# Moving the low half of a recurrent state from GpSimd to VectorE, splitting a block of matmuls around another, and reordering some filler matmuls

## Chip, cores and metric

The kernel runs on one core of one Trainium2 chip, as one launch. The metric is the device time of one execution in microseconds (us); smaller is better. The times shown are medians of several executions, and the profile is of one more execution of the same program.

## What is computed

Four layers follow each other on a tensor `x` of 8 sequences, 512 tokens and 256 channels, each with a residual sum `x = x + layer(x)`. The first becomes a per-channel factor. The second is a mixture of experts (one shared gated unit of width 512 and eight experts of width 256, two of them chosen for each token). The last two are recurrent over the 512 tokens, and they set the order of everything:

```python
# third layer: an LSTM over the tokens, state h and c of 8 x 256
A = xW[t] + h @ Wh                      # four gates: i, f, o, g
c = sigmoid(A_f) * c + sigmoid(A_i) * tanh(A_g)
h = sigmoid(A_o) * tanh(c)
# fourth layer: a second recurrence ("the scan") over the LSTM's output z, state s of 8 x 256
gate = sigmoid(s @ Wh2.T + z[t] @ Wz.T + b)
s = tanh(s * leak + gate * z[t])
```

## The kernel before

**Tiles.** Channels lie on the 128 partitions, in two tiles (`KD = 2`); a token step has 8 columns, one for each sequence. Every float32 operand of a matmul is split into a float16 "high" part and a float16 "low" part (what the high part leaves out), and three of the four products are summed. So a state that comes fresh out of a step is written twice: `h_both` holds the LSTM's state and `s_both` the scan's, each with a high and a low half.

**Steps.** One loop variable `s` runs over the steps of the LSTM, and every engine's program is unrolled over it. In step `s` the LSTM does token `s`, the scan does token `s - 11` (`LAG`), and the mixture of experts of later tokens is worked off in between. The experts work in chunks of 16 tokens (32 chunks), so the order of work repeats every 16 steps. For chunk `c`, `v = s + 23 - 16c` counts the chunk's own steps.

**TensorE in one step**, in program order: the low weights of f and of i, g against the high half of `h`; the high weights of f, then of i, g (`f_done`, `ig_done`); in every eighth step the scan's inputs for the next 8 tokens (`scan_inputs`, 14 matmuls of 64 columns); the scan's low weights; one filler piece (not in a step with scan inputs); the two tiles of gate o, which wait until f has been summed because they share its bank; the scan's high weights, which wait for the low half of `s_both` (`s_lo_ready`); and then all other filler pieces of that step. Filler pieces are `up` and `down` (the experts' two matmuls), `gate` (the LSTM's input projection), `turn` and `router`. The table `PIECES` says at which `v` a piece is due, and `ORDER` sorts the pieces of one step by kind: `gate` comes first. The first gate tile of a chunk (`v == 20`) waits for `x2_low`, which GpSimd writes.

**VectorE in one step**: `early` work (sums of expert outputs, low parts, z); the sum of f (L750 on `fo_ps`); the sum of i and g (L750 on `ig_ps`); `late` work; the products of the cell (`parts`, L767); the sum of o (L750 on `fo_ps` again); the new cell (L773); the scan's sum (L778); one piece of routing; the new `h`, high half first (L788, and as float32 L790); the scan's link (L795); the low half of `h` (L801).

**ScalarE in one step**: a gelu that is due (L475), the scan's new state twice, as the high half of `s_both` (L484) and as float32 `s_hist` (L485), the second gelu (L477), in every eighth step the high part of z (L498), then the tanh of i, g, f (L517), of o (L521), of the cell (L524) and of the scan's gate (L527).

**GpSimd in one step**: in some steps one big subtraction or sum that waits for the low half of `h` of that step and so runs at the start of the next one: `x_lo` of a new chunk (L407, 256 columns), `x_lo` of the LSTM's input (L414), `z_lo` (L420), the output `y` (L426), each of 128 columns. Once per chunk a power (L431, `exp_neg`). Then, in every step: the low half of the scan's state (L438), the leaked state (L440) and its sum with z (L397). All three of them have two inputs in SBUF.

Of the kernel before, what the change touches and what calls it, by code (L numbers as in the profile page):

```python
# [12 lines left out]
P = 128  # L13
# [28 lines left out]
def base(c):  # L42
# [8 lines left out]
    1: [("up", 1, 0)],  # L51
    2: [("up", 1, 1)],
    3: [("up", 1, 2), ("up", 1, 3), ("up", 2, 0), ("up", 2, 1, 0)],
    4: [("up", 2, 1, 1), ("down", 0, 0)],
# [20 lines left out]
ORDER = {"gate": 0, "up": 1, "down": 2, "turn": 3, "router": 4}  # L75
# [37 lines left out]
def build(nc, x, cond, vec_cols, L0_W1, L0_W2, router_W, router_b, w1, w3, w2, W1e, W2e,  # L113
          Wx, Wh, bias_rows, L3_W, out):
    with ExitStack() as ctx:
# [230 lines left out]
        def _(pool):  # L346
# [52 lines left out]
            for s in range(BEGIN, END + 1):  # L399
# [35 lines left out]
                if 0 <= scan < T - 1:  # L435
                    was = s_hist[:, scan // PART % 2, :, scan % PART, :]
                    pool.wait_ge(s_hist_ready, scan + 1)
                    pool.tensor_tensor(s_both[:, (scan + 1) % 2, :, 1, :], was, s_both[:, (scan + 1) % 2, :, 0, :], ALU.subtract)\  # L438
                        .then_inc(s_lo_ready, 1)
                    pool.tensor_tensor(leaked[:, :, :], was, leak[:, :, :], ALU.mult).then_inc(leaked_ready, 1)  # L440
                    add_leaked(scan + 1)

        @block.scalar
        def _(act):
# [43 lines left out]
            for s in range(BEGIN, END + 1):  # L488
# [5 lines left out]
                p = part_at(s, Z_AFTER)  # L494
                if p is not None:
                    wait(act, scan_in_done, p)
                    act.wait_ge(z_ready, p + 1)
                    act.activation(z_p[0][:, :, :], z_of[p % 2], ACT.Copy).then_inc(z_high, 1)  # L498
# [15 lines left out]
                if 0 <= s < T:  # L514
                    now, then = cell_gates[:, s % 2], cell_gates[:, (s + 1) % 2]
                    act.wait_ge(ig_summed, s + 1)
                    act.activation(now[:, 0:3 * HB], gate_sums[:, s % 2, 0:3 * HB], ACT.Tanh, scale=0.5 / SCALE)\  # L517
                       .then_inc(igf_act, 1)
                if 0 <= s < T:
# [11 lines left out]
        def _(dve):  # L531
# [221 lines left out]
            for s in range(BEGIN, END + 1):  # L753
                scan = s - LAG
                early(s)
                if 0 <= s < T:
# [3 lines left out]
                    summed(slice(2 * HB, 3 * HB), fo_ps[half], slice(0, 2), s).then_inc(f_summed, 1)  # L760
                    dve.wait_ge(ig_done, s + 1)
# [43 lines left out]
        def _(pe):  # L805
# [44 lines left out]
            def scan_inputs(p):  # L850
                if p == 0:
                    pe.wait_ge(w_low, len(SPLITS))
                pe.wait_ge(z_split, p + 1)
                wait(pe, s_summed, PART * p)
                for o in range(KD):
                    add(scan_ps[:, 0, o, :], bias_parts[:, :], pick_tok[:, 4 * KD + o], start=(o == 0))
                    for k in range(KD):
                        ins = add_split(scan_ps[:, 0, o, :], [w[:, KD + k, P * o:P * (o + 1)] for w in leak_p],
                                        [a[:, k] for a in z_p])
                ins.then_inc(scan_in_done, 1)  # L860
# [60 lines left out]
            def fill_pieces(s):  # L921
                pieces = [(ORDER[piece[0]], c, piece) for c, v in live(s) for piece in PIECES.get(v, [])]
                return sorted(pieces, key=lambda one: one[0])
# [14 lines left out]
            for s in range(BEGIN, END + 1):  # L938
# [28 lines left out]
                if p is not None:  # L967
                    scan_inputs(p)
                if 0 <= scan < T:
                    s_at = scan % PART * B  # L970
                    pe.wait_ge(s_hi_ready, scan + 1)
                    for o in range(KD):
                        for k in range(KD):
                            add(scan_ps[:, 0, o, s_at:s_at + B], leak_p[1][:, k, P * o:P * (o + 1)],
                                s_both[:, scan % 2, k, 0, :])
                pieces = fill_pieces(s)
                if 0 <= s < T:
# [8 lines left out]
                    ins.then_inc(o_done, 1)  # L986
                if 0 <= scan < T:
# [54 lines left out]
```

## Time and profile before

| what | value |
|---|---|
| median of 3 runs | 1266.42 us (1265.16 to 1266.99) |
| the profiled execution | 1264.71 us, of which its span is 1262.9 us |
| busy share of the span | TensorE 94%, its weight loads 87%, VectorE 87%, ScalarE 60%, GpSimd 41% |
| granted TensorE clock, mean | 0.966 |
| chain of waits, share of the span | TensorE 60%, VectorE 20%, GpSimd 8%, ScalarE 5%, issue 5%, DMA 1% |

The profiled execution's time has 1.8 us outside its span, and it lies 1.7 us under the median of the other three. A busy share is an average; what a change is worth is read from single steps. The length of a step can be read as the distance between two consecutive instructions of L788, the write of the high half of `h`.

### The profile page before, as it was taken

The numbers are of one execution on the slowest core, as the hardware profiler recorded it, in microseconds if no ns is written. First come the engines' busy times: TensorE is split into PE (matmuls) and PEld (weight loads), VectorE is DVE, ScalarE is ACT, GpSimd is POOL, SyncE is SP. The second block draws the span as 40 slices with busy tenths as digits, with TensorE's granted clock in tenths as the row PEclk, the third lists the DMA queues.
The fourth block names the chain that finished last, engine by engine and source line by source line (L and its number), as shares of the span: only waits on it lengthen the run. The fifth ranks groups of instructions, "written<-read, shape, count | busy, mean of one in ns | idle before, by whom it ended". The sixth has DMA issues, their size and how long they took to land.

```text
span 1262.9 us, 78858 instructions
## 1 busy us (share of the span) xinstructions
PE 1192.3 (94%) x31764; PEld 1103.6 (87%) x31764; DVE 1105.0 (87%) x6769; ACT 758.5 (60%) x3844; POOL 512.1 (41%) x1813
## 2 busy tenths in 40 slices
PE   4799999999999999999999999999999999999963
PEld 4689999999999999999999999999999999999862
DVE  5889999999999999999999999999999999999763
ACT  3556666666666666666666666666666666666543
POOL 3114444443444444344444434444443444443333
PEclk8999999999999999999999999999999999999755
DMA  9000000000000000000000000000000000000000
GB/s 302 7 7 11 13 8 11 13 12 10 13 12 9 10 13 12 11 12 12 9 11 13 12 11 12 13 11 8 12 13 10 12 12 9 6 9 9 6 6 8
DMA packets 34622, 22.44 MB, mean 18 GB/s; under 512 B 19280, under 2 KB 33232, under 8 KB 34256
## 3 DMA queue, kind: packets, MB, share of 16 engines
q1 hardware_dynamic: 33024, 17.31, 4.9%
q8 instruction: 249, 4.08, 1.4%
q14 instruction: 117, 0.96, 0.3%
q10 hardware_dynamic: 1232, 0.10, 0.1%
HBM read 13.20 MB, written 4.19 MB: 14 GB/s over the span
## 4 chain that ended last, share of the span: by engine, by line
PE 60%; DVE 20%; POOL 8%; ACT 5%; issue 5%; DMA 1%; POOLq 0%; ACTq 0%; DVEq 0%
PE up_ps L826 14%; PE ig_ps L826 14%; PE fo_ps L826 14%; PE tok_ps L826 12%; PE scan_ps L826 7%; DVE gate_sums L750 5%; POOL exp_neg L431 3%; ACT cell_gates L521 2%; DVE parts L767 2%; DVE hid_hi L663 2%; DVE h L790 2%; DVE moe_sum L649 2%; DVE s_links L795 1%; DVE h_both L801 1%; ACT tanh_c L524 1%
## 5 line engine op out<-in xcount | busy, mean ns | idle before, releaser
L826 PE MATMUL fo_ps<-h_both,Wh_lo 128*128 128x8 f16 x4096 | 255.7, 168 | 20.7 <-DVE h_both L788 15.4
L826 PEld LDWEIGHTS fo_ps<-h_both,Wh_lo 128*128 128x128 f16 x4096 | 185.6, 97 | 83.0 <-DVE h_both L788 44.9
L438 POOL TENSOR_TENSOR s_both<-s_hist,s_both 128x16 f16<-128x16 f32 x511 | 111.5, 218 | 351.8 <-ACT s_hist L485 351.8
L826 PE MATMUL fo_ps<-h_both,Wh_hi 128*128 128x16 f16 x4096 | 250.7, 169 | 0.9
L750 DVE TENSOR_REDUCE gate_sums<-fo_ps 128x16 f32<-128x32 f32 x1024 | 192.3, 188 | 45.1 <-PE fo_ps L826 39.7
L521 ACT ACTIVATE cell_gates<-gate_sums 128x16 f32<-128x16 f32 x512 | 110.5, 216 | 195.7 <-DVE gate_sums L750 195.7
L517 ACT ACTIVATE cell_gates<-gate_sums 128x48 f32<-128x48 f32 x512 | 124.4, 243 | 147.0 <-DVE gate_sums L750 146.5
L826 PE MATMUL up_ps<-x_hi,W1e_hi 128*128 128x128 f16 x1024 | 193.2, 219 | 3.6 <-DVE hid_hi L663 3.1
L826 PE MATMUL up_ps<-x_lo,W1e_hi 128*128 128x128 f16 x1024 | 193.5, 219 | 0.0
L826 PE MATMUL up_ps<-x_hi,W1e_lo 128*128 128x128 f16 x1024 | 193.3, 219 | 0.0
L484 ACT ACTIVATE s_both<-s_links 128x16 f16<-128x16 f32 x511 | 117.4, 230 | 104.2 <-DVE s_links L795 94.4
L826 PEld LDWEIGHTS fo_ps<-h_both,Wh_hi 128*128 128x128 f16 x4096 | 175.1, 96 | 2.3 <-DVE h_both L801 1.4
L826 PE MATMUL ig_ps<-h_both,Wh_hi 128*128 128x16 f16 x4096 | 176.5, 169 | 0.0
L826 PE MATMUL ig_ps<-h_both,Wh_lo 128*128 128x8 f16 x4096 | 175.0, 166 | 0.0
L397 POOL TENSOR_TENSOR s_add<-s_add,leaked 128x16 f32<-128x16 f32 x512 | 126.6, 247 | 74.1 <-POOL leaked L440 1.3
L826 PE MATMUL tok_ps<-W2e_hi,hid_hi 128*128 128x256 f16 x512 | 139.5, 273 | 4.7 <-DVE hid_lo L674 3.6
L826 PE MATMUL tok_ps<-W2e_lo,hid_hi 128*128 128x256 f16 x512 | 139.7, 273 | 0.0
L826 PE MATMUL tok_ps<-W2e_hi,hid_lo 128*128 128x256 f16 x512 | 139.7, 273 | 0.0
L826 PEld LDWEIGHTS ig_ps<-h_both,Wh_lo 128*128 128x128 f16 x4096 | 139.0, 96 | 0.0
L826 PEld LDWEIGHTS ig_ps<-h_both,Wh_hi 128*128 128x128 f16 x4096 | 138.9, 96 | 0.0
L826 PE MATMUL scan_ps<-s_both,leakW_lo 128*128 128x8 f16 x2048 | 124.2, 166 | 10.9 <-ACT s_both L484 10.9
L674 DVE TENSOR_TENSOR hid_lo<-hid,hid_hi 128x256 f16<-128x256 f32 x320 | 134.2, 420 | 0.0
(164 smaller groups left out, 4549.0 us busy)
## 6 DMA issues: line engine op xcount, KB each, us to landing
x_in<-x_dram SPq DMA_DIRECT2D x32, 128.0 KB, 3.2
out_dram<-y SPq DMA_DIRECT2D x64, 64.0 KB, 2.0
W1e_sb<-W1e_dram SPq DMA_DIRECT2D x4, 512.0 KB, 9.2
W2e_sb<-W2e_dram SPq DMA_DIRECT2D x4, 512.0 KB, 8.8
w_sb<-w_dram SPq DMA_DIRECT2D x3, 512.0 KB, 8.4
Wx_sb<-Wx_dram SPq DMA_DIRECT2D x1, 1024.0 KB, 9.9
Wh_sb<-Wh_dram SPq DMA_DIRECT2D x1, 1024.0 KB, 11.1
gateW<-L_W_dram SPq DMA_DIRECT2D x2, 256.0 KB, 3.5
```

What stands on the lines that cost most here:

```text
L397: pool.tensor_tensor(add[:, :, :, 1], add[:, :, :, 0], leaked[:, :, :], ALU.add).then_inc(add_ready, 1)
L431: pool.tensor_tensor(exp_neg[:, :], euler[:, :], neg_logits[:, :], ALU.pow)\
L438: pool.tensor_tensor(s_both[:, (scan + 1) % 2, :, 1, :], was, s_both[:, (scan + 1) % 2, :, 0, :], ALU.subtract)\
L484: act.activation(s_both[:, (scan + 1) % 2, :, 0, :], s_pre, ACT.Tanh, scale=0.5).then_inc(s_hi_ready, 1)
L517: act.activation(now[:, 0:3 * HB], gate_sums[:, s % 2, 0:3 * HB], ACT.Tanh, scale=0.5 / SCALE)\
L521: act.activation(now[:, 4 * HB:5 * HB], gate_sums[:, s % 2, 3 * HB:4 * HB], ACT.Tanh, scale=0.5 / SCALE)
L649: ins = dve.scalar_tensor_tensor(out=moe_sum[:, :], in0=got, scalar=combine[:, c % 2, q - SHARED:q - SHARED + 1], in1=moe_sum[:, :], op0=A ...
L663: return dve.scalar_tensor_tensor(out=to[:, (UNITS * c + q) % 3], in0=glu_tmp[:, q, :], scalar=0.5 / SCALE ** 2, in1=up_ps[q][:, 2:4, :].r ...
L674: dve.tensor_tensor(hid_p[1][:, r], hid[:, r], hid_p[0][:, r], ALU.subtract).then_inc(hid_ready, 1)
L750: return dve.tensor_reduce(gate_sums[:, s % 2, to].rearrange("p (j b) -> p j b", b=B), ps[:, :, tiles, at:at + B].rearrange("p a j b -> p ...
L767: dve.scalar_tensor_tensor(out=parts[:, :, :], in0=pairs[:, :, 0:HB], scalar=1.0, in1=pairs[:, :, HB:2 * HB], op0=ALU.add, op1=ALU.mult)\
L826: return mm(to, w, a, start=start, stop=True, skip_group_check=True)
```

## The change

The low half of the scan's state is no longer subtracted by GpSimd but by VectorE, between the sum of f and the sum of i, g. The scan's inputs are issued in two halves, one output tile ahead of gate o and one behind it, and in such a step the scan's low weights follow behind. The high part of z is computed by ScalarE behind the tanh of i, g, f instead of ahead of it. The first gate tiles of a chunk are sorted behind `up` and `down` in their step, and some `up` pieces are due one step earlier.

```diff
-    1: [("up", 1, 0)],
-    2: [("up", 1, 1)],
-    3: [("up", 1, 2), ("up", 1, 3), ("up", 2, 0), ("up", 2, 1, 0)],
-    4: [("up", 2, 1, 1), ("down", 0, 0)],
+    1: [("up", 1, 0), ("up", 1, 1, 0)],
+    2: [("up", 1, 1, 1), ("up", 1, 2, 0)],
+    3: [("up", 1, 2, 1), ("up", 1, 3), ("up", 2, 0), ("up", 2, 1)],
+    4: [("down", 0, 0)],
...
-ORDER = {"gate": 0, "up": 1, "down": 2, "turn": 3, "router": 4}
+ORDER = {"gate": 0, "up": 1, "down": 2, "first gate": 3, "turn": 4, "router": 5}
...
                     pool.wait_ge(s_hist_ready, scan + 1)
-                    pool.tensor_tensor(s_both[:, (scan + 1) % 2, :, 1, :], was, s_both[:, (scan + 1) % 2, :, 0, :], ALU.subtract)\
-                        .then_inc(s_lo_ready, 1)
                     pool.tensor_tensor(leaked[:, :, :], was, leak[:, :, :], ALU.mult).then_inc(leaked_ready, 1)
...
-                p = part_at(s, Z_AFTER)
-                if p is not None:
-                    wait(act, scan_in_done, p)
-                    act.wait_ge(z_ready, p + 1)
-                    act.activation(z_p[0][:, :, :], z_of[p % 2], ACT.Copy).then_inc(z_high, 1)
...
                     act.activation(now[:, 0:3 * HB], gate_sums[:, s % 2, 0:3 * HB], ACT.Tanh, scale=0.5 / SCALE)\
                        .then_inc(igf_act, 1)
+                p = part_at(s, Z_AFTER)
+                if p is not None:
+                    wait(act, scan_in_done, p)
+                    act.wait_ge(z_ready, p + 1)
+                    act.activation(z_p[0][:, :, :], z_of[p % 2], ACT.Copy).then_inc(z_high, 1)
...
                     summed(slice(2 * HB, 3 * HB), fo_ps[half], slice(0, 2), s).then_inc(f_summed, 1)
+                if 0 <= scan - 1 < T - 1:
+                    dve.wait_ge(s_hist_ready, scan)
+                    dve.tensor_tensor(s_both[:, scan % 2, :, 1, :],
+                                      s_hist[:, (scan - 1) // PART % 2, :, (scan - 1) % PART, :],
+                                      s_both[:, scan % 2, :, 0, :], ALU.subtract).then_inc(s_lo_ready, 1)
+                if 0 <= s < T:
                     dve.wait_ge(ig_done, s + 1)
                     summed(slice(0, 2 * HB), ig_ps[half], slice(0, 4), s).then_inc(ig_summed, 1)
...
-            def scan_inputs(p):
-                if p == 0:
-                    pe.wait_ge(w_low, len(SPLITS))
-                pe.wait_ge(z_split, p + 1)
-                wait(pe, s_summed, PART * p)
-                for o in range(KD):
-                    add(scan_ps[:, 0, o, :], bias_parts[:, :], pick_tok[:, 4 * KD + o], start=(o == 0))
...
+            def scan_inputs(p, o):
+                if o == 0:
+                    if p == 0:
+                        pe.wait_ge(w_low, len(SPLITS))
+                    pe.wait_ge(z_split, p + 1)
+                    wait(pe, s_summed, PART * p)
+                add(scan_ps[:, 0, o, :], bias_parts[:, :], pick_tok[:, 4 * KD + o], start=(o == 0))
...
-                pieces = [(ORDER[piece[0]], c, piece) for c, v in live(s) for piece in PIECES.get(v, [])]
+                pieces = [(ORDER["first gate" if v == 20 else piece[0]], c, piece)
+                          for c, v in live(s) for piece in PIECES.get(v, [])]
...
+                if p is not None:
+                    scan_inputs(p, 0)
+                elif 0 <= scan < T:
+                    scan_low()
                 if 0 <= s < T:
                     if p is None:
                         fill(pieces[:1])
...
+                if p is not None:
+                    scan_inputs(p, 1)
+                    scan_low()
                 if 0 <= scan < T:
                     pe.wait_ge(s_lo_ready, scan + 1)
```

## Rows read from the trace of the kernel before

**Rows 1.** Windows view, one stretch: busy us (instructions) of PE, PEld, DVE, ACT, POOL; clock.

```profile
600.00:800.00 200.00, 197.64 (x5404) 184.14 (x5403) 182.59 (x1137) 123.95 (x642) 87.70 (x307) 1.00 0.05 11
```

**Rows 2.** Timeline, VectorE: starts of seven steps (start us, us, instruction).

```profile
640.91 0.17 DVE L788 SCALAR_TENSOR_TENSOR h_both<-cell_gates,tanh_c 128x16 f16<-128x16 f32 x1
...
645.67 0.17 DVE L788 SCALAR_TENSOR_TENSOR h_both<-cell_gates,tanh_c 128x16 f16<-128x16 f32 x1
...
647.95 0.18 DVE L788 SCALAR_TENSOR_TENSOR h_both<-cell_gates,tanh_c 128x16 f16<-128x16 f32 x1 [0.18 <-ACT tanh_c L524]
...
652.71 0.17 DVE L788 SCALAR_TENSOR_TENSOR h_both<-cell_gates,tanh_c 128x16 f16<-128x16 f32 x1
...
655.20 0.17 DVE L788 SCALAR_TENSOR_TENSOR h_both<-cell_gates,tanh_c 128x16 f16<-128x16 f32 x1
...
657.52 0.17 DVE L788 SCALAR_TENSOR_TENSOR h_both<-cell_gates,tanh_c 128x16 f16<-128x16 f32 x1
...
659.77 0.17 DVE L788 SCALAR_TENSOR_TENSOR h_both<-cell_gates,tanh_c 128x16 f16<-128x16 f32 x1
```

**Rows 3.** Timeline of the step from 659.77: VectorE, then ScalarE, then GpSimd.

```profile
660.08 0.16 DVE L801 TENSOR_TENSOR h_both<-h,h_both 128x16 f16<-128x16 f32 x1
660.16 0.48 DVE L649 SCALAR_TENSOR_TENSOR moe_sum<-tok_ps,combine,moe_sum 128x256 f32<-128x256 f32 x1
660.60 0.19 DVE L750 TENSOR_REDUCE gate_sums<-fo_ps 128x16 f32<-128x32 f32 x1
660.79 0.23 DVE L750 TENSOR_REDUCE gate_sums<-ig_ps 128x32 f32<-128x64 f32 x1
660.94 0.42 DVE L674 TENSOR_TENSOR hid_lo<-hid,hid_hi 128x256 f16<-128x256 f32 x1
661.33 0.19 DVE L767 SCALAR_TENSOR_TENSOR parts<-cell_gates 128x32 f32<-128x32 f32 x1
661.44 0.18 DVE L750 TENSOR_REDUCE gate_sums<-fo_ps 128x16 f32<-128x32 f32 x1
661.55 0.17 DVE L773 SCALAR_TENSOR_TENSOR cell_gates<-parts 128x16 f32<-128x16 f32 x1
...
660.33 0.22 ACT L485 ACTIVATE s_hist<-s_links 128x16 f32<-128x16 f32 x1
...
660.63 0.22 POOL L438 TENSOR_TENSOR s_both<-s_hist,s_both 128x16 f16<-128x16 f32 x1 [1.48 <-ACT s_hist L485]
```

**Rows 4.** Timeline of the step from 640.91: GpSimd, then TensorE.

```profile
641.52 0.48 POOL L414 TENSOR_TENSOR x_lo<-x2T,x_hi 128x128 f16<-128x128 f32 x1 [1.24 <-DVE h_both L801]
...
642.05 0.20 PE L826 MATMUL ig_ps<-pick_tok,bias_parts 128*128 128x64 bf16 x1
```

**Rows 5.** Timeline of the step from 647.95: TensorE, VectorE, GpSimd.

```profile
649.60 0.26 PE L826 MATMUL scan_ps<-s_both,leakW_hi 128*128 128x16 f16 x4 [0.16 <-POOL s_both L438]
...
649.51 0.26 DVE L767 SCALAR_TENSOR_TENSOR parts<-cell_gates 128x32 f32<-128x32 f32 x1
...
649.51 0.22 POOL L440 TENSOR_TENSOR leaked<-s_hist,leak 128x16 f32<-128x16 f32 x1
```

**Rows 6.** Waits view, ScalarE: engine and line, what it waited for, us in total, times, longest.

```profile
ACT cell_gates L521 <- DVE gate_sums L750: 195.7, 512, 0.8
```

**Rows 7.** Timeline of two more steps: GpSimd's big operations, and VectorE beside the first.

```profile
673.86 0.67 POOL L407 TENSOR_TENSOR x_lo<-x1T,x_hi 128x256 f16<-128x256 f32 x1 [1.24 <-DVE h_both L801]
...
674.08 0.19 DVE L750 TENSOR_REDUCE gate_sums<-fo_ps 128x16 f32<-128x32 f32 x1
...
646.31 0.54 POOL L426 TENSOR_TENSOR y<-s_add,s_hist 128x128 f32<-128x128 f32 x1 [1.30 <-DVE h_both L801]
```

**Rows 8.** Timeline around us 1052: a VectorE operation that starts inside a big GpSimd one.

```profile
1052.04 0.52 POOL L426 TENSOR_TENSOR y<-s_add,s_hist 128x128 f32<-128x128 f32 x1 [1.59 <-ACT s_hist L485]
...
1052.31 0.53 DVE L674 TENSOR_TENSOR hid_lo<-hid,hid_hi 128x256 f16<-128x256 f32 x1
1052.76 0.20 DVE L767 SCALAR_TENSOR_TENSOR parts<-cell_gates 128x32 f32<-128x32 f32 x1
```

More of the change, by code:

```diff
@@ L848, in gate_tile @@
                     ins.then_inc(inputs_done, 1)
-            def scan_inputs(p):
-                if p == 0:
-                    pe.wait_ge(w_low, len(SPLITS))
-                pe.wait_ge(z_split, p + 1)
-                wait(pe, s_summed, PART * p)
-                for o in range(KD):
-                    add(scan_ps[:, 0, o, :], bias_parts[:, :], pick_tok[:, 4 * KD + o], start=(o == 0))
[L857 to L860, printed above, removed]
+            def scan_inputs(p, o):
[5 more added lines that the diff above has]
+                add(scan_ps[:, 0, o, :], bias_parts[:, :], pick_tok[:, 4 * KD + o], start=(o == 0))
+                for k in range(KD):
+                    ins = add_split(scan_ps[:, 0, o, :], [w[:, KD + k, P * o:P * (o + 1)] for w in leak_p],
+                                    [a[:, k] for a in z_p])
+                if o == KD - 1:
+                    ins.then_inc(scan_in_done, 1)
             def up(c, q, part, only=None):
@@ L966, in _, with scan_low @@
                 p = part_at(s, SCAN_INPUTS_AFTER)
[L967 to L970, printed above, removed]
+                def scan_low():
                     pe.wait_ge(s_hi_ready, scan + 1)
@@ L975, in _ @@
                                 s_both[:, scan % 2, k, 0, :])
+                s_at = scan % PART * B
                 pieces = fill_pieces(s)
+                if p is not None:
+                    scan_inputs(p, 0)
+                elif 0 <= scan < T:
+                    scan_low()
                 if 0 <= s < T:
```

## The prediction

> **What bounds the kernel.** The table comes first: TensorE is busy for 94% of the span and VectorE for 87%, but no share says what one edit is worth. The windows view of 200 us in the middle has TensorE busy for 197.6 us at full granted clock (1.00, the 2.4 GHz level) [rows 1]: its program has hardly a gap there, and VectorE has some 9% free. So two loops of nearly the same length run side by side: the LSTM's own (write h, matmuls, sums, tanh, cell, tanh, write h) and TensorE's program of one step.
>
> Next the timeline, which I cut into steps at the writes of h. A step that nothing disturbs takes 659.77 - 657.52 = 2.25 us [rows 2]. Some steps of the period of 16 take longer, the same ones in each period: the two from 640.91 take 4.76 together, 0.26 over two normal ones; the two from 647.95 take 4.76, again 0.26 too much; the one from 655.20, a step with scan inputs, takes 2.32, so 0.07 too much. These three places, not the average, are what there is to win.
>
> **What stands in the three places.** In the step from 640.91 TensorE's next instruction behind the scan's low weights is the first gate tile, and it starts at 642.05, 0.05 after GpSimd's x_lo ended (641.52 + 0.48) [rows 4]. That is 1.14 us into the step, while the sum of i, g, which needs all matmuls in front, starts 1.02 into a step (660.79 - 659.77) [rows 3]: TensorE stood still for at least 0.12. What it lost it lacks behind, and the next step starts late. In the step from 647.95 the scan's high weights start at 649.60, after a wait for GpSimd's low half of s [rows 5]: the power of that chunk had held GpSimd. The same step has a second loss: parts took 0.26 there against 0.19 in a normal step [rows 3, 5], and GpSimd's leaked started in the same hundredth. In the step from 655.20 gate o stands behind 14 input matmuls, and the sum of o comes late.
>
> **The edits, one by one.**
>
> *First gate tiles at the end, up pieces earlier.* At v = 20 the first piece is now down(0, 0), whose operands VectorE writes before the sum of f; the gates come last, when x_lo is long there. Three up matmuls leave the overfull step v = 4 for v = 1; TensorE's order passes no DMA queue. I take all of 0.26 per chunk; the lower bound is the 0.12 of idle time.
>
> *Low half of s on VectorE, seen from TensorE.* The scan's high weights no longer wait behind GpSimd's power. What is late next is leaked and its sum with z; VectorE's link needs that only after the new h, just ahead of L801, which stands 0.31 into the next step [rows 3]. I take 0.26 per chunk (lower bound: the 0.16 that the wait shows).
>
> *Scan inputs on both sides of o.* Two such steps per chunk, at most 0.07 each. In one of them (v = 10) gate, up and down pieces fill TensorE, and o waits for the sum of f; what is saved ahead of o is then missing behind it. I take 0.07 once, bounds 0 and 0.14.
>
> *High part of z behind the tanh of i, g, f.* Nothing: ScalarE waits for the sum of o in all 512 steps, 195.7 us in total, 0.38 on average [rows 6], and the copy goes into that gap. Behind it stand the tanh of o and of the cell; without that cover, a delay as long as the gap would cost 64 times 0.38, 24 us. GpSimd, which uses the copy, waits for the low half of the next h anyway.
>
> Sum of the gains: 0.59 per chunk. Of 32 chunks the first lie before the scan's first token, so 30 count: 17.7 us. In the 11 steps after the LSTM's end the scan runs alone, and there the low half is on the path: GpSimd starts 0.08 after s_hist and takes 0.22 (660.55, 660.63) [rows 3], the same subtraction on VectorE 0.16 (L801) plus some 0.04; 0.1 each, 1.1 us.
>
> *The price on VectorE.* The subtraction stands between two sums, and the second one leads to h. In the normal step they start 0.19 apart [rows 3], because TensorE needs that long between them. The first occupies VectorE for 0.11, as the same form does ahead of the cell (661.44 to 661.55); a subtraction of this form lets the next one start after 0.08 (660.08 to 660.16). 0.11 + 0.08 = 0.19: it fits to the hundredth. Its input is there: s_hist ends at 660.55, the subtraction could start at 660.71. Behind it in VectorE's queue stand the sum of i, g and with it the whole step, so each 0.01 that doesn't fit costs 5 us over 511 steps. I take 0. Bounds: nothing, and 0.04 if the first sum holds VectorE as long as the sum of i, g does (660.79 to 660.94, 0.15).
>
> For VectorE's small operations the Trainium skill (Perfetto Trace Analysis, Optimizing Scalar/DVE Operations) gives a fixed part of about 125 ns with a PSUM source and about 60 ns with SBUF. By that, an estimate, 0.125 + 0.033 and 0.060 + 0.017 make 0.235 instead of 0.19, 23 us over 511 steps, and the change would lose. The row of the same sum ahead of the cell (0.11) speaks against it.
>
> *The price against GpSimd.* Parts, with two inputs in SBUF, lost 0.07 when a small GpSimd operation of two inputs started with it [rows 5]. The subtraction has two inputs in SBUF as well. In a normal step GpSimd's leaked will start where L438 does now, at 660.63, and the subtraction at 660.71, 0.08 later: just clear, 0; bound 0.07. In the other seven steps of the period a big GpSimd operation is still running there. How long that one blocks, one place shows: L674 started 0.27 into y (0.52 long), took 0.53 instead of 0.42, and the next instruction came 0.45 after it instead of 0.39 [rows 3, 8]. So it was held for 0.06 to 0.11; y lets go 0.14 to 0.19 before its end; I take 0.17. For x_lo of 256 columns: 673.86 + 0.67 - 0.17 = 674.36; the subtraction could have started at 674.08 + 0.11, and the sum of i, g comes at 674.44 instead of 674.27 [rows 7]: 0.17, once per chunk. For y: let go at 646.31 + 0.54 - 0.17 = 646.68 [rows 7]; this step began at 645.67 and TensorE 0.03 late (it is 2.28 long [rows 2]), so its sums would stand at 646.53 and 646.72, and the second moves to 646.76: 0.04, twice per chunk. z_lo and the other x_lo, 0.61 into the step and 0.48 long [rows 4], let go at 0.92, before the subtraction at 0.94: 0. Together 0.25 per chunk, 7.5 us. Bounds: 0, and 41 us if each blocks to its end (0.34, twice 0.21, four times 0.15).
>
> The Trainium skill (SBUF — State Buffer, SBUF: two separate sides) says that VectorE with two SBUF inputs and GpSimd share a port pair, which the first one holds for its whole instruction. That there is a hold, rows 5 and 8 show; that it lasts to the end, they don't (0.07 of an operation of 0.22).
>
> **Sum.** -17.7 - 1.1 + 7.5 = -11.3 us. The profiled execution took 1264.7 us, so 1253.4; it lies 1.7 under the median of the runs, so 1255 as a median. What this kernel's measurement can tell from no change is about 0.2%, 2.5 us.
>
> **Rivals** (as medians).
>
> *The subtraction meets no hold.* GpSimd has read what it needs before 0.94 in all steps. Then 7.5 us less: 1247.6. For it: the one place of rows 8 is one place. Against it: parts in rows 5. 0.25.
>
> *The stalls go elsewhere.* Each gain comes at its lower bound (0.12 + 0.16 + 0), 8.4 us, because TensorE's program is as full as rows 1 show, and the blocks cost their 7.5 us: 1264.4, no change. 0.14.
>
> *Slower: the subtraction doesn't fit between the sums.* One mechanism, in every step: f's sum holds VectorE for 0.15 and not 0.11, i, g comes 0.04 late, 20 us: 1275. It decides from 0.022 per step on, where it eats the 11.3 us. For it: VectorE has nothing left to 0.19. Against it: the row of o. The small-operation figures named above go with this case. 0.10.
>
> *Slower: blocks to the end of each GpSimd operation.* 41 us, and in normal steps 660.85 + 0.08 instead of 660.79, 0.14 in nine of 16 steps, 38 us: 1264.7 - 18.8 + 79 + 1.7 = 1327. Rows 5 and 8 contradict it. This is where the rule on the port pair, read to the letter, leads. 0.02.
>
> *No hold, and both input steps gain:* another 0.07 per chunk, 1245.5. 0.04.
>
> **Numbers.** The forecast, 1255 (1250 to 1260), has 0.45. Faster: 0.45 + 0.25 + 0.04 and 0.06 of the second rival, 0.80; within 0.2%: 0.07; slower: 0.10 + 0.02 and 0.01, 0.13. The range of 8 in 10 goes from 1244, under the first and the last rival, to 1267, over the second.
>
> **What would show it.** L801 stays 0.31 into a step. The subtraction starts some 0.94 into a normal step and takes 0.16, and the sum of i, g stays at 1.02; if it stands at 1.04 or later, the third rival holds. The pairs from 640.91 and 647.95 become two steps of 2.25 each, the steps with x_lo of a new chunk become about 2.42, those with y 0.04 longer than without. The wait of TensorE for the low half of s is gone except at the end. The prediction is wrong if the freed steps stay at 2.3 or more, or if the normal step isn't 2.25.

## The result

The changed kernel takes 1253.99 us (median of 4 runs, 1253.34 to 1254.64), the kernel before 1266.30: a ratio of 0.9904 (95% interval 0.9887 to 0.9921), 12.3 us less. The forecast was 1255, inside 1244 to 1267. The profiled execution took 1253.34 us, span 1251.5, against 1264.71 before; by its sum I had 1253.4.

The total is closer than its terms deserve. The holds (the time in which a running GpSimd operation keeps a VectorE operation waiting) were larger than I said, and two things that I hadn't counted made up for it. That is what most of the experiments are about.

**The profile after.** The page's table of engines (busy us, share, instructions) and the first line of its chain that ended last:

```profile
PE 1189.9 (95%) x31764; PEld 1098.4 (88%) x31764; DVE 1115.3 (89%) x7280; ACT 758.5 (61%) x3844; POOL 424.2 (34%) x1302
...
PE 80%; DVE 12%; ACT 4%; issue 3%; POOL 1%; DMA 0%; ACTq 0%; POOLq 0%; DVEq 0%
```

VectorE's share rose from 87 to 89%, GpSimd's fell from 41 to 34%, as the edit says. The chain is where the time shows: GpSimd had 8% of it and VectorE 20%, now they have 1% and 12%, and TensorE 80% instead of 60%. The windows view of the same 200 us as in [rows 1] agrees:

```profile
600.00:800.00 200.00, 199.38 (x5469) 185.27 (x5465) 185.71 (x1242) 126.26 (x654) 72.78 (x221) 1.00 0.05 11
```

TensorE is busy for 199.4 us of 200 instead of 197.6, at the same granted clock. The steps say where it gained. These are VectorE's writes of h in the timeline after, as in [rows 2], with L788 become L792:

```profile
642.84 0.18 DVE L792 SCALAR_TENSOR_TENSOR h_both<-cell_gates,tanh_c 128x16 f16<-128x16 f32 x1 [0.18 <-ACT tanh_c L522]
645.09 0.17 DVE L792 SCALAR_TENSOR_TENSOR h_both<-cell_gates,tanh_c 128x16 f16<-128x16 f32 x1
647.35 0.18 DVE L792 SCALAR_TENSOR_TENSOR h_both<-cell_gates,tanh_c 128x16 f16<-128x16 f32 x1
649.60 0.18 DVE L792 SCALAR_TENSOR_TENSOR h_both<-cell_gates,tanh_c 128x16 f16<-128x16 f32 x1
651.84 0.18 DVE L792 SCALAR_TENSOR_TENSOR h_both<-cell_gates,tanh_c 128x16 f16<-128x16 f32 x1
654.16 0.18 DVE L792 SCALAR_TENSOR_TENSOR h_both<-cell_gates,tanh_c 128x16 f16<-128x16 f32 x1
...
658.66 0.18 DVE L792 SCALAR_TENSOR_TENSOR h_both<-cell_gates,tanh_c 128x16 f16<-128x16 f32 x1
660.97 0.18 DVE L792 SCALAR_TENSOR_TENSOR h_both<-cell_gates,tanh_c 128x16 f16<-128x16 f32 x1
...
667.72 0.18 DVE L792 SCALAR_TENSOR_TENSOR h_both<-cell_gates,tanh_c 128x16 f16<-128x16 f32 x1
670.15 0.17 DVE L792 SCALAR_TENSOR_TENSOR h_both<-cell_gates,tanh_c 128x16 f16<-128x16 f32 x1
672.40 0.18 DVE L792 SCALAR_TENSOR_TENSOR h_both<-cell_gates,tanh_c 128x16 f16<-128x16 f32 x1
674.65 0.18 DVE L792 SCALAR_TENSOR_TENSOR h_both<-cell_gates,tanh_c 128x16 f16<-128x16 f32 x1
676.89 0.18 DVE L792 SCALAR_TENSOR_TENSOR h_both<-cell_gates,tanh_c 128x16 f16<-128x16 f32 x1
```

Both long pairs of [rows 2] are gone: the power's pair from 642.84 takes 2.25 + 2.26, that of the first gate tiles from 672.40 takes 2.25 + 2.24. Of the two input steps the one from 649.60 takes 2.24, but now the step behind it takes 2.32. Two other places have grown: 2.31 from 658.66 (GpSimd's `y`) and 2.43 from 667.72 (`x_lo` of a new chunk).

One period shows a pattern, the whole trace its size. The following table gives, for each profiled execution, the median distance between consecutive writes of h at each place of the period (steps 32 to 495, so 29 periods), in ns. A column with two places is their sum; the last column is the sum over all 16.

```
                         v=4,5   v=6    v=7,8   v=10    v=11   v=14   v=2         all 16
                         gates   y      power   inputs  next   y      inputs,x_lo
before                   4769    2276   4761    2318    2248   2245   2319        36664
after                    4497    2342   4510    2249    2318   2313   2440        36403
e1_only_low              4772    2339   4504    2319    2248   2321   2442        36683
e2_only_order            4549    2251   4781    2318    2248   2246   2319        36442
e3_only_inputs           4772    2275   4764    2246    2320   2248   2246        36606
e4_low_on_gpsimd         4551    2257   4787    2246    2321   2246   2246        36386
e5_x_lo_halves           4500    2343   4513    2250    2317   2329   2290        36306
e6_y_parts               4497    2274   4538    2246    2320   2246   2444        36301
e7_all_parts             4497    2275   4524    2246    2321   2246   2282        36119
e8_second_parts_later    4495    2279   4574    2248    2319   2250   2328        36297
e9_old_pieces            4558    2342   4505    2246    2317   2320   2440        36465
e10_z_high_back          4493    2338   4506    2248    2318   2318   2443        36404
e11_three_parts          4493    2276   4544    2248    2319   2244   2284        36136
e12_low_behind_ig        4523    2366   4550    2314    2249   2322   2258        36648
```

**Why two places grew.** Timeline after: the normal step from 665.47, then VectorE and GpSimd in the `y` step from 658.66 and in the `x_lo` step from 667.72:

```profile
665.47 0.18 DVE L792 SCALAR_TENSOR_TENSOR h_both<-cell_gates,tanh_c 128x16 f16<-128x16 f32 x1
665.78 0.16 DVE L805 TENSOR_TENSOR h_both<-h,h_both 128x16 f16<-128x16 f32 x1
666.30 0.19 DVE L748 TENSOR_REDUCE gate_sums<-fo_ps 128x16 f32<-128x32 f32 x1 [0.36 <-PE fo_ps L830]
666.41 0.17 DVE L761 TENSOR_TENSOR s_both<-s_hist,s_both 128x16 f16<-128x16 f32 x1
666.50 0.22 DVE L748 TENSOR_REDUCE gate_sums<-ig_ps 128x32 f32<-128x64 f32 x1
...
666.33 0.22 POOL L438 TENSOR_TENSOR leaked<-s_hist,leak 128x16 f32<-128x16 f32 x1 [1.43 <-ACT s_hist L483]
...
659.60 0.25 DVE L761 TENSOR_TENSOR s_both<-s_hist,s_both 128x16 f16<-128x16 f32 x1
659.77 0.21 DVE L748 TENSOR_REDUCE gate_sums<-ig_ps 128x32 f32<-128x64 f32 x1
...
659.30 0.52 POOL L426 TENSOR_TENSOR y<-s_add,s_hist 128x128 f32<-128x128 f32 x1 [1.21 <-DVE h_both L805]
...
668.65 0.38 DVE L761 TENSOR_TENSOR s_both<-s_hist,s_both 128x16 f16<-128x16 f32 x1
668.95 0.21 DVE L748 TENSOR_REDUCE gate_sums<-ig_ps 128x32 f32<-128x64 f32 x1
...
668.33 0.67 POOL L407 TENSOR_TENSOR x_lo<-x1T,x_hi 128x256 f16<-128x256 f32 x1 [1.41 <-DVE h_both L805]
```

In the normal step the subtraction starts 0.94 into the step, and the sum of i, g follows 0.09 later, at 1.03. In the `x_lo` step the sum follows 0.30 behind the subtraction. I take as the moment at which a held operation is let go the start of the next one, less the distance that the two have undisturbed: here 668.95 - 0.09 = 668.86, 0.14 before GpSimd's operation ended (668.33 + 0.67 = 669.00). In the `y` step the same sum gives 659.77 - 0.09 = 659.68, again 0.14 before the end at 659.82. In the normal step `leaked` ends at 666.55, and 0.14 before that is 666.41, just where the subtraction starts: nothing is lost, and nothing is to spare.

### The profile page after: what moved, and what is told of

Its sections match the earlier page's. It is cut to its first block, busy times and chain, and to the rows that moved or that the text cites. A ratio compares the mean times of both kernels' runs of the same rounds, so it can differ in the third digit from the quotient of the medians.

```text
span 1251.5 us, 78858 instructions
## 1 busy us (share of the span) xinstructions
PE 1189.9 (95%) x31764; PEld 1098.4 (88%) x31764; DVE 1115.3 (89%) x7280; ACT 758.5 (61%) x3844; POOL 424.2 (34%) x1302
## 4 chain that ended last, share of the span: by engine, by line
PE 80%; DVE 12%; ACT 4%; issue 3%; POOL 1%; DMA 0%; ACTq 0%; POOLq 0%; DVEq 0%
PE fo_ps L830 21%; PE ig_ps L830 18%; PE up_ps L830 18%; PE tok_ps L830 15%; PE scan_ps L830 8%; DVE gate_sums L748 3%; ACT cell_gates L519 2%; DVE moe_sum L647 1%; DVE parts L771 1%; ACT tanh_c L522 1%; DVE h_both L792 1%; DVE hid_hi L661 1%; DVE glu_tmp L654 1%; DVE s_both L761 1%; DVE h L794 1%
## 5 line engine op out<-in xcount | busy, mean ns | idle before, releaser
L438 POOL TENSOR_TENSOR leaked<-s_hist,leak 128x16 f32<-128x16 f32 x511 | 112.8, 221 | 395.3 <-ACT s_hist L483 395.3
L397 POOL TENSOR_TENSOR s_add<-s_add,leaked 128x16 f32<-128x16 f32 x512 | 147.2, 288 | 74.4 <-POOL leaked L438 1.7
```

The lines of the kernel that those rows point to most:

```text
L397: pool.tensor_tensor(add[:, :, :, 1], add[:, :, :, 0], leaked[:, :, :], ALU.add).then_inc(add_ready, 1)
```

## The experiments

Ratios are to the kernel before, measured in the same series, with 95% intervals. The changed kernel was timed only in the series of the result, where the kernel before took 1266.30 us; in the three series of the experiments it took 1264.66 to 1265.83. So differences between an experiment and the changed kernel are read from ratios and from the steps, and those of medians are rough by 1 to 2 us. The edits are shown in part; `...` stands for lines left out. The first four take the change apart.

**e1_only_low**: before, with only the low half moved to VectorE.

```diff
-                    pool.tensor_tensor(s_both[:, (scan + 1) % 2, :, 1, :], was, s_both[:, (scan + 1) % 2, :, 0, :], ALU.subtract)
...
+                    dve.tensor_tensor(s_both[:, scan % 2, :, 1, :],
...
```

> The kernel before with the low half of s on VectorE, all else as before. My theory: it frees the two steps around the power (0.26 per chunk, about 7.8 us, and about 1 us in the steps of the scan alone), and pays for GpSimd's big operations that hold the subtraction: 0.12 per chunk in the step with x_lo of a new chunk (half of its hold hides behind the late sum of o there), 0.07 in each of two steps with y, 0.02 with z: about 8.4 us. Sum: 1265 to 1268, no gain. Rival: this edit is where the gain is from (GpSimd's share of the chain of waits falls from 8% to 1%): 1257 or less.

1264.2 us, 0.9989 (0.9979 to 0.9998). The power's pair falls from 4761 to 4504 and the `x_lo` and `y` places rise by 123, 76 and 63: what this edit gains per chunk it pays back at three other places (16 steps: 36664 to 36683).

**e2_only_order**: before, with only the new table of pieces and the first gate tiles last in their step.

```diff
-ORDER = {"gate": 0, "up": 1, "down": 2, "turn": 3, "router": 4}
+ORDER = {"gate": 0, "up": 1, "down": 2, "first gate": 3, "turn": 4, "router": 5}
...
```

> The kernel before with the new table of pieces and the first gate tiles behind the others, all else as before. My theory: the two steps at v = 4 and 5 become normal, 0.27 per chunk, 8 us: 1258, and the power's two steps stay 0.26 too long. Rival: the waiting goes elsewhere, under 3 us.

1257.28 us, 0.9942 (0.9926 to 0.9959): by itself the largest part. The gates' pair falls by 220; 52 of it stay, because in the second of its steps GpSimd, which has the low half to write, comes to its last sum just as VectorE's `parts` starts.

**e3_only_inputs**: before, with the scan's inputs on both sides of o and the high part of z behind the tanh.

```diff
-                    scan_inputs(p)
+                    scan_inputs(p, 0)
...
+                if p is not None:
+                    scan_inputs(p, 1)
+                    scan_low()
...
```

> The kernel before with the scan's inputs on both sides of gate o and the high part of z behind the tanh of i, g, f. My theory: of the two steps with inputs per chunk the one at v = 2 becomes normal, the one at v = 10 gives its 0.07 to the next step because TensorE has no room: 2.2 us, 1264. Rival: both gain, 4.5 us, 1262. Second rival: the high part of z now delays the tanh of o, slower than 1266.

1262.96 us, 0.9982 (0.9973 to 0.9992). Each input step gains 72 or 73; behind v = 10 the next step loses the same 72, behind v = 2 nothing is lost. That is the split that I had forecast. This edit also moves the high part of z; e10 below shows that this part does nothing.

**e4_low_on_gpsimd**: the changed kernel, with the low half back on GpSimd.

```diff
+                    pool.tensor_tensor(s_both[:, (scan + 1) % 2, :, 1, :], was, s_both[:, (scan + 1) % 2, :, 0, :], ALU.subtract)
...
-                    dve.tensor_tensor(s_both[:, scan % 2, :, 1, :],
...
```

> The changed kernel with the low half of s back on GpSimd. My theory: both other edits add, 10 us: 1256, within 3 us of the changed kernel; the steps with x_lo, y and z have no late sum of i, g, and the power's two steps are 0.26 too long again. Rival: without the low half on VectorE most of the gain is lost, 1262 or more.

1256.59 us, 0.9930 (0.9913 to 0.9946): slower than the changed kernel by 2.6 us in the medians and 3.3 us by the ratios, whose intervals still overlap. By the steps the two are alike (36386 and 36403). The power's pair is back at 4787, and the timeline of its first step shows both reasons:

```profile
644.73 0.16 DVE L801 TENSOR_TENSOR h_both<-h,h_both 128x16 f16<-128x16 f32 x1
...
646.00 0.27 DVE L767 SCALAR_TENSOR_TENSOR parts<-cell_gates 128x32 f32<-128x32 f32 x1
646.19 0.18 DVE L750 TENSOR_REDUCE gate_sums<-fo_ps 128x16 f32<-128x32 f32 x1
...
644.21 1.65 POOL L431 TENSOR_TENSOR exp_neg<-euler,neg_logits 128x8 f32<-128x8 f32 x1
645.83 0.22 POOL L438 TENSOR_TENSOR s_both<-s_hist,s_both 128x16 f16<-128x16 f32 x1
646.00 0.22 POOL L440 TENSOR_TENSOR leaked<-s_hist,leak 128x16 f32<-128x16 f32 x1
```

The power delays the low half, and `leaked` then meets `parts`: the sum of o follows 0.19 behind `parts` instead of 0.11, so `parts` was let go at 646.08, 0.14 before `leaked` ended (646.22). What e4 loses is not in the steady steps. One part is the end, where the scan runs alone; VectorE's links in the timeline, first of after, then of before:

```profile
1229.58 0.23 DVE L799 TENSOR_TENSOR_SCAN s_links<-s_turn,s_add 128x32 f32<-128x32 f32 x1
...
1231.25 0.23 DVE L799 TENSOR_TENSOR_SCAN s_links<-s_turn,s_add 128x32 f32<-128x32 f32 x1 [0.30 <-ACT s_turn L525]
```

```profile
1239.96 0.23 DVE L795 TENSOR_TENSOR_SCAN s_links<-s_turn,s_add 128x32 f32<-128x32 f32 x1
...
1241.72 0.23 DVE L795 TENSOR_TENSOR_SCAN s_links<-s_turn,s_add 128x32 f32<-128x32 f32 x1 [0.30 <-ACT s_turn L527]
```

1.67 per step instead of 1.76, some 1 us over 11 steps. Another 1 us is told under what I had not expected. The rest isn't accounted for: in the profiled executions it stands ahead of the first write of h (62.0 and 60.3 us), which varies by more than that from trace to trace whatever was edited.

The next ones test the hold: if it depends on when a GpSimd operation ends, shorter operations must free the subtraction.

**e5_x_lo_halves**: the changed kernel, `x_lo` of a new chunk in two halves of 128 columns.

```diff
-                        pool.tensor_tensor(x1_p[1][:, c % 2], x1T[:, c % 3], x1_p[0][:, c % 2], ALU.subtract)
+                        for k in range(KD):
+                            ins = pool.tensor_tensor(x1_p[1][:, c % 2, k], x1T[:, c % 3, k], x1_p[0][:, c % 2, k],
+                                                     ALU.subtract)
...
```

> The changed kernel with x_lo of a new chunk as two GpSimd operations of 128 columns instead of one of 256, at the same place. My theory: GpSimd blocks VectorE only until shortly before the end of the operation that runs; the first half lets go before the subtraction is due, and the subtraction gets in before the second. So the sum of i, g in that step goes from 1.25 back to about 1.05, the step from 2.44 to 2.26, 5 us in all: 1249. Rival: any GpSimd work on SBUF at that time slows VectorE, however it is cut, or the subtraction waits for something else (its input, its own engine): nothing changes, 1254.

1250.43 us, 0.9888 (0.9870 to 0.9906). Timeline of that step, VectorE and GpSimd:

```profile
667.73 0.17 DVE L763 TENSOR_TENSOR s_both<-s_hist,s_both 128x16 f16<-128x16 f32 x1
667.82 0.23 DVE L750 TENSOR_REDUCE gate_sums<-ig_ps 128x32 f32<-128x64 f32 x1
...
668.58 0.21 DVE L779 SCALAR_TENSOR_TENSOR cell_gates<-parts 128x16 f32<-128x16 f32 x1
668.72 0.18 DVE L784 TENSOR_REDUCE s_sums<-scan_ps 128x16 f32<-128x32 f32 x1
...
667.40 0.81 POOL L408 TENSOR_TENSOR x_lo<-x1T,x_hi 128x128 f16<-128x128 f32 x2 [1.41 <-DVE h_both L807]
...
668.54 0.23 POOL L397 TENSOR_TENSOR s_add<-s_add,leaked 128x16 f32<-128x16 f32 x1
```

The subtraction is free: 0.17, and the sum follows 0.09 behind it. The step falls from 2440 to 2290 and not to normal, because two operations end later than one (0.81 after the start, not 0.67), and GpSimd's sum now starts 0.04 ahead of the cell: the cell takes 0.21 instead of 0.17, and the next sum follows 0.14 behind its start and not 0.09.

**e6_y_parts**: the changed kernel, `y` in two parts of 48 and 16 columns per channel tile.

```diff
+                    for at in (slice(0, 48), slice(48, PTOK)):
+                        ins = pool.tensor_tensor(y[:, p % 2].rearrange("p k t b -> p k (t b)")[:, :, at],
+                                                 z_of[p % 2][:, :, at],
...
```

> The changed kernel with y as two GpSimd operations, 48 and 16 token columns of each half, instead of one. My theory: the two steps with y per chunk lose their 0.07 (2.31 to 2.25, and 2.34 to 2.28), 4 us: 1250. Rival: nothing changes, or GpSimd's longer work makes another step late.

1251.22 us, 0.9890 (0.9873 to 0.9908). Both `y` steps are free again (2274 and 2246, as before), but GpSimd reaches the power later, so the power's pair loses 28 to the same meeting of GpSimd's sum and the cell as in e5; that is the second half of the rival named above.

**e7_all_parts**: e5 and e6 together, and `z_lo` in the same two parts.

```diff
+                    for at in (slice(0, 48), slice(48, PTOK)):
+                        ins = pool.tensor_tensor(z_p[1][:, :, at], z_of[p % 2][:, :, at], z_p[0][:, :, at], ALU.subtract)
...
```

> The changed kernel with x_lo in two halves, and y and z_lo in two parts of 48 and 16 token columns each. My theory: the prices add, 5 + 4 + 1 us: 1244. Rival: the longer GpSimd work (one more operation in each of five steps) pushes the leaked state's sum into the products of the cell, and less than half of it comes.

1248.06 us, 0.9863 (0.9843 to 0.9884): 36119 per period, 284 less than the changed kernel, and its interval lies below that of the changed kernel: with e11, the fastest version found, but not the 1244 that I had forecast. What is left of the holds stands in two steps, 2279 (v = 7) and 2282 (v = 2), where the cell is late as in e5.

**e8_second_parts_later**: as e7, with the second part behind `leaked` instead of ahead of it.

```diff
                     pool.tensor_tensor(leaked[:, :, :], was, leak[:, :, :], ALU.mult).then_inc(leaked_ready, 1)
+                for to, one, other, op, done in second:
+                    pool.tensor_tensor(to, one, other, op).then_inc(done, 1)
...
```

> As the run with all big GpSimd operations in two parts, but with the second part between the leaked state and its sum instead of right behind the first. My theory, that what counts is only which GpSimd operation starts just ahead of a VectorE operation with two SBUF inputs: the sum with z no longer starts in the last 0.05 us before the cell's update in the step after the power and in the step with x_lo, so these two go from 2.28 to 2.25; 2 us less, 1246. Rival within it: VectorE's hid_lo (two SBUF inputs) stands where the second parts of y and z_lo come, so they start late and hold the products of the cell by up to 0.05 in four steps: no gain, 1248 to 1252. Rival against it: nothing moves.

1251.96 us, 0.9900 (0.9883 to 0.9916), slower than e7 by the steps (36297 per period against 36119) and at the end of the range of the first rival, though by another meeting than the one named there. The power's first step is normal, but now the second parts push GpSimd's sum onto `parts`, as the timeline of the `x_lo` step shows:

```profile
669.64 0.27 DVE L781 SCALAR_TENSOR_TENSOR parts<-cell_gates 128x32 f32<-128x32 f32 x1
669.84 0.18 DVE L758 TENSOR_REDUCE gate_sums<-fo_ps 128x16 f32<-128x32 f32 x1
...
669.64 0.23 POOL L397 TENSOR_TENSOR s_add<-s_add,leaked 128x16 f32<-128x16 f32 x1
```

**e11_three_parts**: as e7, with `x_lo`, and the `y` ahead of the power, in three parts.

```diff
+                        for k, at in ((0, slice(0, TOK)), (1, slice(0, 64)), (1, slice(64, TOK))):
+                            ins = pool.tensor_tensor(x1_p[1][:, c % 2, k, at], x1T[:, c % 3, k, at],
...
```

> As the run with all big GpSimd operations in two parts, but x_lo, and y in the step before the power, in three parts, one operation more each. My theory: one more operation moves all that GpSimd does behind it by 0.14, so the leaked state's sum starts behind the start of the cell's update and not 0.05 ahead of it; the step with x_lo and the step after the power go from 2.28 to 2.25 or 2.26, 1 to 2 us: 1246 to 1247. Rival: the leaked state's product now starts less than 0.07 ahead of the products of the cell and holds those instead: 1248.

1248.74 us, 0.9863 (0.9847 to 0.9880): no gain over e7, as the rival said. The cell is free, but `leaked` now meets `parts` (2284 in the `x_lo` step, 2299 in the power's first).

The last three test single terms.

**e9_old_pieces**: the changed kernel with the old table of pieces; the first gate tiles stay last in their step.

```diff
...
-    3: [("up", 1, 2, 1), ("up", 1, 3), ("up", 2, 0), ("up", 2, 1)],
-    4: [("down", 0, 0)],
+    3: [("up", 1, 2), ("up", 1, 3), ("up", 2, 0), ("up", 2, 1, 0)],
+    4: [("up", 2, 1, 1), ("down", 0, 0)],
```

> The changed kernel with the table of pieces of before; the first gate tiles stay behind the others. My theory: TensorE's program of step v = 4 is three up matmuls too long again (0.17), and of that about 0.1 per chunk shows as a late next step: 3 us, 1257. Rival: the table does nothing, the order alone frees the two steps: 1254.

1256.99 us, 0.9939 (0.9923 to 0.9956). The gates' pair is 61 longer: the order gives 211 of its 272, the earlier pieces the rest.

**e10_z_high_back**: the changed kernel with the high part of z ahead of the tanh of i, g, f again.

```diff
+                    act.activation(z_p[0][:, :, :], z_of[p % 2], ACT.Copy).then_inc(z_high, 1)
...
                     act.wait_ge(ig_summed, s + 1)
...
-                    act.activation(z_p[0][:, :, :], z_of[p % 2], ACT.Copy).then_inc(z_high, 1)
```

> The changed kernel with the high part of z ahead of the tanh of i, g, f again. My theory: no change, 1254; in both places it lies in a gap of ScalarE. Rival: it delays that tanh and with it 64 steps by 0.03 or more: 1256.

1254.97 us, 0.9918 (0.9902 to 0.9935), 36404 per period: nothing, as forecast. In the waits view after, ScalarE's wait for the sum of o has shrunk from the 195.7 us of [rows 6] but is still there to cover the copy:

```profile
ACT cell_gates L519 <- DVE gate_sums L748: 162.4, 449, 0.5
```

**e12_low_behind_ig**: the changed kernel with the subtraction behind the sum of i, g.

```diff
-                    dve.tensor_tensor(s_both[:, scan % 2, :, 1, :],
...
                     summed(slice(0, 2 * HB), ig_ps[half], slice(0, 4), s).then_inc(ig_summed, 1)
+                    dve.tensor_tensor(s_both[:, scan % 2, :, 1, :],
...
```

> The changed kernel with the subtraction behind the sum of i and g instead of in front of it. My theory: it meets no hold there (the sum of i, g at 1.03 in all steps, 13 us), but the late work of VectorE, which ends just when the tanh of i, g, f does, comes 0.07 later in nearly every step, 33 us: 1274, slower than before. Rival: VectorE has room there too, and without the holds it is 1241.

1262.15 us, 0.9976 (0.9965 to 0.9986), 8 us slower than the changed kernel, but not the loss in every step that I had expected. Timeline of a step from 653.10:

```profile
654.13 0.22 DVE L748 TENSOR_REDUCE gate_sums<-ig_ps 128x32 f32<-128x64 f32 x1
654.27 0.16 DVE L763 TENSOR_TENSOR s_both<-s_hist,s_both 128x16 f16<-128x16 f32 x1
654.35 0.47 DVE L672 TENSOR_TENSOR hid_lo<-hid,hid_hi 128x256 f16<-128x256 f32 x1
654.75 0.18 DVE L770 SCALAR_TENSOR_TENSOR parts<-cell_gates 128x32 f32<-128x32 f32 x1
...
654.32 0.23 POOL L397 TENSOR_TENSOR s_add<-s_add,leaked 128x16 f32<-128x16 f32 x1
```

The sum of i, g stands at 1.03 in nearly all places, but the late work is pushed back by 0.08 and, where it has two SBUF inputs, runs into GpSimd's sum (0.47 instead of 0.41): `parts` starts at 1.65 instead of 1.56, and the step takes 2.31. Where the late work reads PSUM, most of the 0.08 vanishes in the time in which `parts` would have waited for the tanh anyway (steps of 2.25 to 2.27). So the place between the sums is the cheaper one.

## Why the prediction was right, and where it was off

*First gate tiles.* 0.26 per chunk forecast, 0.272 measured (4769 to 4497); e2 shows it with this edit alone, e9 divides it. Right.

*Low half, seen from TensorE.* 0.26 forecast, 0.251 measured; e1 has 0.257 with this edit alone, and e4 loses it again. Right.

*Scan inputs.* One step gains 0.07, behind the other it is given back: right (e3). In the changed kernel the 0.07 doesn't show, since the step that keeps it is the one that `x_lo` makes long.

*High part of z.* Nothing: right (e10).

*Subtraction between the sums.* It costs nothing in a normal step: right, within a hundredth (0.94, 1.03, steps of 2245 to 2249). The third rival, 1275, needed 0.022 per step. By the fixed parts in the Trainium skill (Perfetto Trace Analysis, Optimizing Scalar/DVE Operations) the prediction's estimate was 0.235 for the two small operations together. The rows from 666.30 to 666.50 show 0.20: 0.11 for the sum out of PSUM, where the estimate had 0.158, and 0.09 for the subtraction, where it had 0.077. So here the trace doesn't agree with the page's figure for PSUM.

*Holds by GpSimd.* The mechanism was right, two sizes were not. For `x_lo` I took 0.17; it is 0.19 (2440, against the 2246 that the step has with the inputs split and the low half on GpSimd, e4). For `y` I took 0.04, and it is 0.066 and 0.068. The step of the prediction that failed is "I take 0.17" for how long before its end the operation lets go: it is 0.14, the near end of the 0.14 to 0.19 that I had read from [rows 8]. For one of the two `y` steps I also carried over that TensorE is 0.03 late, which holds for v = 6 only (2276 before, but 2245 at v = 14). By the same 0.03, `z_lo` and the other `x_lo` let go at 0.95 into a step and not at 0.92, so they too hold the subtraction, by 10 to 20 ns, where I had put nothing. Together the holds come to about 0.34 per chunk and not 0.25, the rival without a hold is out, and so is the one that holds to the end of each operation. The second, in which each gain comes at its lower bound, is out by the two pairs. The Trainium skill (SBUF — State Buffer, SBUF: two separate sides) has the port pair held for the whole instruction; five places above show VectorE let go 0.14 us before the end in the profile, so the trace agrees on the hold and not on its end. Spans on GpSimd are rough in the profile; whether its end is drawn late or the hold ends early isn't shown, and for the sum it makes no difference.

*The end.* 1.1 forecast; 0.09 for each of 11 steps, 1.0. Right.

*The sum.* In steady steps the gain is 36664 - 36403 = 261 ns per period, over 29 periods 7.6 us; my terms give (0.59 - 0.25) * 29 = 9.9. The 2.3 between them are the holds' 0.09 per period, less the 0.01 that the first gate tiles gained above theirs. The rest of the 11.4 us by which the spans differ (1262.9 and 1251.5) is read from the writes of h in the two traces. The end gives 1.0, as forecast. The steps ahead of the steady stretch and behind it give 0.85; the forecast's 30th period had 0.34 for them. And 2.0 us come from where I had nothing: 1.0 from irregular long steps (last section), and 1.0 ahead of the first write of h. That write comes 59.0 to 63.2 us after the start in the fourteen traces, whatever was edited, so this last part says nothing of the change. 7.6 + 1.0 + 0.85 + 1.0 + 1.0 make 11.4. That the total agreed to 0.1 is luck; the argument itself is good to about 2 us.

*What the low half is worth.* The description of the edit suggests that the move to VectorE is the change. By e1 and e4 it is worth nothing in the steady steps, about 1 us at the end and about 1 in irregular steps; TensorE's order of pieces brings 1265.04 - 1257.28 = 7.8 of the 12 us by itself (e2), and with the inputs on both sides of o 8.5 (e4). The move does pay once GpSimd's operations are short enough: then most of the holds go and the gain stays (e7 has 36119, e4 36386). Short operations with the low half still on GpSimd were not run, so how much of this they would give by themselves is argued, not shown; the power's pair, which splitting doesn't touch, is 4787 in e4 and 4524 in e7.

## What to carry to other kernels

An operation that leaves a crowded engine takes its conflicts along: look not only whether the new engine has a gap of that length, but also which operation of the other engine is running at that moment, and when it lets go. Where two engines hold each other, as these two do (next section), splitting the long operation can be worth more than moving the short one, until the extra parts delay something into the next meeting (e8, e11). And a table of filler work that makes one step overfull costs a whole wait behind it; the cheapest gain here was to issue the work that waits last.

## What the runs showed that I had not expected

**When GpSimd lets VectorE go.** In all cases read here, a small VectorE operation with two SBUF inputs that starts while a GpSimd operation of two inputs runs is let go 0.14 us before that operation's end, unless it comes later than that anyway: `x_lo` of 0.67, `y` of 0.52, `leaked` of 0.22 (e4), GpSimd's sum of 0.23 ahead of the cell (e5: 668.72 - 0.09 = 668.63, end 668.77) and on `parts` (e8: 669.84 - 0.11 = 669.73, end 669.87). Over the whole trace after, the subtraction was held (0.18 us or longer) 177 times by one of the four big operations, and let go 0.130 to 0.137 before its end each time. So a small GpSimd operation holds only in its first 0.08 us, and a VectorE operation that starts 0.08 or more behind its start, as the subtraction in the normal step does, loses nothing. The power is an exception: in e4 it runs from 644.21 to 645.86, and the low half of h, which VectorE subtracts at 644.73 from two SBUF inputs, takes its usual 0.16 beside it. Why it differs wasn't tried.

The hold works the other way too. In a step after, GpSimd's sum starts 0.05 behind a VectorE operation of 256 columns with two SBUF inputs and takes 0.45, where it takes 0.23 in other steps; VectorE first, then GpSimd:

```profile
648.52 0.41 DVE L672 TENSOR_TENSOR hid_lo<-hid,hid_hi 128x256 f16<-128x256 f32 x1
...
648.57 0.45 POOL L397 TENSOR_TENSOR s_add<-s_add,leaked 128x16 f32<-128x16 f32 x1
```

**Long steps that belong to the program.** Some steps, not with the period of 16, are mostly 0.15 to 0.3 us longer than others at their place. They come at mostly the same steps in the traces of before, e2, e3 and e4, among them the one from 652.71 to 655.20 in [rows 2], and at another set of steps in those of after, e1 and e7: the set goes with VectorE's program, which has one more instruction per step in the second group. The first line is the scan's link in that step, from the timeline of before; the other two are of the waits view of before and of after (VectorE waiting for nothing that the profile shows; us, times, longest):

```profile
653.14 0.23 DVE L795 TENSOR_TENSOR_SCAN s_links<-s_turn,s_add 128x32 f32<-128x32 f32 x1 [0.17 <-issue]
```

```profile
DVE s_links L795 <- issue: 1.7, 10, 0.2
```

```profile
DVE s_links L799 <- issue: 1.1, 6, 0.2
```

The stops can be placed by counting. If all of VectorE's records in a trace are numbered from 0, its waits on semaphores included, then the links of these 10 and 6 stops are just those whose number leaves 63 when divided by 128. Between 200 and 1150 us, where the two traces have 9 and 4 of them, such a link starts 0.34 to 0.36 after the start of the instruction ahead of it; all others, over 400 in each, start at most 0.18 after it, 0.085 in the median. Of the 20 steps between 32 and 487 of before that are over 0.1 us too long, 18 contain such a record, against 53 of all 456; of after, 12 of 13, against 57. Not every such record costs something: most show nothing, the link 0.25. So the stops go with every 128th instruction of VectorE, and one more instruction per step moves them to other steps, some to places where they cost less.

What steps of 32 to 495 take beyond the median of their place (those over 20 ns) adds up to 5.75 us before and 4.0 after; it lies between 5.7 and 6.2 in the four traces with the low half on GpSimd, and between 3.9 and 5.3 in the ten with it on VectorE. Part of it is made good by steps that come out shorter: with those counted, 5.0 us are left before and in e4, and 4.0 after. This is the 1.0 us of the sum above, and as much of what e4 loses against the changed kernel. The data are the same in both groups, so the set goes with the program; what happens in VectorE at such an instruction isn't shown.
